# A reordered schedule in a token, attention and expert kernel: group 2's first steps, masks, gates, E products and layer 1 change their places

## The chip, the cores and the metric

One Trainium2 chip, one of its cores. The metric is the device time in microseconds (us) of one execution of the kernel, the median of the runs shown; a profiled execution of the same kernel gives the trace. Engines are written as in the trace: PE is TensorE's products and PEld its weight loads, DVE is VectorE, ACT is ScalarE, POOL is GpSimd, SP is SyncE.

## The reference

Eight images x of 64 channels, 128 time steps and 64 places are cut to patches, transformed, and projected to 1024 tokens of 64 numbers. Then comes a causal attention without softmax, with 8 heads, and a mixture of 8 experts of three layers with batch norms, each followed by a layer norm. Cut to what matters:

```python
h = tokens(x, W)                       # pad, patches of 16, stride 8, rfft, @ W.T: (8, 1024, 64)

qs = einsum('bti,hij->bhtj', h, Q)
Omega = einsum('bhtj,buj->bhtu', qs, h) * tril(ones)
es = einsum('hij,buj->bhui', E, h)
h = layernorm(h + einsum('bhtu,bhui->bti', Omega, es))

w = softmax(mean(h, axis=0) @ Wr + br)             # gates: (1024, 8)
z = relu(bn1(einsum('bfd,edh->bfeh', h, W1) + b1))
z = relu(bn2(einsum('bfeh,ehk->bfek', z, W2) + b2))
y = einsum('bfeh,ehd->bfed', z, Wo) + bo
h = layernorm(h + einsum('bfed,fe->bfd', y, w))
```

## The kernel before

Each engine has its own list of instructions, written out by hand in one function; the engines meet only at semaphores. All arithmetic is in 32-bit floats. An image pair fills the 128 partitions.

The work has three stages. **Tokens:** a small product of the tokenizer weight with the transform (`wg`, `dft_sb`) gives the patch weights `a_w`. Then eight token units (four image pairs, two halves each) multiply `x_sb` by `a_w`; ACT and DVE each copy half of a unit's result to `s_t` (`tokens(u)`, four copies an engine). Odd and even units use banks 4, 5 and 2, 3 in turn; the last one, unit 7, uses banks 6 and 7 (`r_bank` and `f_bank`). x comes in 16 pieces on SP's DMA queue, two image pairs at a time; all small inputs of this stage come on ACT's queue.

**Attention:** the causal product is done in 16 groups m of 256 tokens of one image pair (four column groups of four pairs), one per period. A group has `queries`, `inter` (queries by the running state of the tokens before), `scores` (within blocks of 64), `values`, `outputs` (by `e_c`, made of E), `residual` and `variance`; all but the last three come in two halves. DVE masks each half's scores into `o_sb`, ACT copies the values to `w_t`. `token_rows(m)` turns a group's tokens into rows (`s_tok`), `state(m)` multiplies them to the group's own state, DVE copies it to `st_sb`, and POOL adds it to the running state `g_sb`. Token rows use the upper half of `f_bank`, states the lower; `token_rows(m)` on PE waits for the copy of state m-1. The periods overlap: in period m PE also does the queries and the first scores of group m+1, state m+2, token rows m+3, and outputs, residual and variance of group m-1. The normalization of group m-1 is DVE's last work in the period. Groups 0 to 2 have their token rows, and groups 0 and 1 their states, ahead of the first period, between the token units.

The gates of the first half of the tokens are made inside the periods, counted from `HOOK` = 10: logits in period 10, ScalarE's exponent and DVE's gates in it, `gate_rows` in period 11, `bias_rows` in period 12, each through `f_bank`. SP writes the gates to memory and reads them back spread over partitions (`w_bc`).

**Experts:** 32 steps s, each `layer1`, ACT's `hidden1`, `layer2` and DVE's `hidden2`; layer 3 and the output norm once for four steps.

`keep_clock(n)` issues n products of a tile of zeros, of 512 columns, whose result nobody reads. Lines that the change touches: L756 is every product of PE (its helper `mm`), L331 to L348 are ACT's first DMAs, L515 the token copies on DVE, L525 the copies of token rows, L533 the copies of states, L543 the masks, L551 and L554 the normalization, L576 the gates, L400 the root, L949 the gate rows.

The PE order around the first token units, before:

```python
keep_clock(4)
pe.wait_ge(a_act, 2)
pe.wait_ge(a_dve, 2)
tokens(0)
tokens(1)
pe.wait_ge(const_loaded, 32)
```

`const_loaded` reaches 32 when both `dup` (masks, identity of 64, centering matrix `c_mat`) and `ident` have landed.

Of the kernel before, what the change touches and what calls it, by code (L numbers as in the profile page):

```python
# [35 lines left out]
def build(nc, x, tok_w, att_q, att_e, wr, br, w1, b1, g1, be1, m1, v1, w2, b2, g2, be2, m2, v2, wo, bo,  # L36
# [8 lines left out]
    with ctx:  # L45
# [282 lines left out]
        def _(act):  # L328
# [4 lines left out]
            act.dma_start(dup[:, :, :], dup_in).then_inc(const_loaded, 16)  # L333
            act.dma_start(ident[:, :], ident_in).then_inc(const_loaded, 16)
# [67 lines left out]

            def exponent(hf):
                act.wait_ge(lg_sub, hf + 1)
                nc.scalar.activation(ex[:, :, :], lg[:, :, :], ACT.Exp).then_inc(ex_done, 1)
# [23 lines left out]
            for m in range(NG):  # L429
# [17 lines left out]

            def hidden1(s):
                ep = s % EP
                for j in range(2):  # L450
                    act.wait_ge(z1_mm, 2 * s + j + 1)
                    if s >= 2:

                        act.wait_ge(z2_mm, 2 * (s - 2) + j + 1)
                    rows = scb[:, :, 0, :] if j == 0 else swp[:, :, :]
                    nc.scalar.activation(h1[:, s % 2, j, :], bank[z1_ring[(2 * s + j) % 4]][:, :], ACT.Relu,  # L456
                                         bias=rows[:, 1, ep:ep + 1], scale=rows[:, 0, ep:ep + 1]).then_inc(h1_done, 1)
# [37 lines left out]
        def _(dve):  # L495
            nc.vector.memset(warm[:, :], 0.0).then_inc(warm_zeroed, 1)
            for r in range(2):
# [6 lines left out]
                last.then_inc(a_dve, 1)  # L504
            dve.wait_ge(a_act, 2)
# [83 lines left out]
            dve.wait_ge(e_mm, 1)  # L589
            nc.vector.tensor_copy(e_c[:, :, :, :].rearrange("p a h d -> p (a h d)"), bank[r_bank][:, :]).then_inc(e_done, 1)  # L590
# [27 lines left out]
            token_rows(2)  # L618
            tokens(7)
            mask_scores(0, 0)  # L620
# [133 lines left out]
        def _(pe):  # L754
# [3 lines left out]
            def keep_clock(n):  # L758

                for _ in range(n):  # L760
                    mm(bank[unit_bank(1)][:, :], warm[:, 0:128], warm[:, :])

            pe.wait_ge(warm_zeroed, 1)
            keep_clock(3)
            pe.wait_ge(wg_loaded, 64)
# [110 lines left out]
            def outputs(m):  # L876
# [8 lines left out]
                else:  # L885
                    pe.wait_ge(bo_done, 1)
# [70 lines left out]
            keep_clock(4)  # L957
# [4 lines left out]
            pe.wait_ge(const_loaded, 32)  # L962
# [8 lines left out]
            pe.wait_ge(e_loaded, 32)  # L971
            for var in range(2):
                for hp in range(HP):
                    for half in range(2):
                        at = D * (HP * var + hp)
                        last = mm(bank[r_bank][ROWS[half], at:at + D], e_nat[:, hp, half ^ var, :], c_mat[0:64, :])
            last.then_inc(e_mm, 1)
# [8 lines left out]
            token_rows(2)  # L986
# [3 lines left out]

            for m in range(NG):
                if m + 1 < NG:
                    queries(m + 1, 0)
                if m + 1 < NG:
                    inter(m, 0)
                    scores(m, 1)
                else:
                    scores(m, 1)
                    inter(m, 0)
                values(m, 0)  # L1000
                if m == HOOK:
                    pe.wait_ge(st_done, m + 3)
                    logits(0, f_bank)
                if m == HOOK + 1:
                    pe.wait_ge(st_done, m + 3)
                    gate_rows(0, f_bank)
                if m == HOOK + 2:
                    pe.wait_ge(st_done, m + 3)
                    bias_rows(0, f_bank)
                if m + 1 < NG:  # L1010
                    queries(m + 1, 1)
                if m >= 1:
                    outputs(m - 1)
                    residual(m - 1)
# [167 lines left out]
```

## Time and profile before

| | |
|---|---|
| median of 3 runs | 358.07 us (357.09 to 358.5) |
| the profiled execution, its own time | 358.37 us |
| its span in the trace | 356.6 us |
| busy PE, PEld | 335.3 us (94%), 212.5 us (60%) |
| busy DVE, ACT, POOL | 185.6 us (52%), 164.1 us (46%), 57.1 us (16%) |
| mean granted clock of TensorE | 0.976 |

The profiled execution's own time is 1.8 us longer than its span, which runs from the first to the last instruction. A busy PE is not PE at its peak, as its products are pipelined. The granted clock is a share of full speed: 1.00 is 2.4 GHz and 0.50 is 1.2 GHz.

### The profile page before, as it was taken

What the parts mean: (1) busy time and instruction counts of PE and PEld (TensorE: products, weight loads), DVE (VectorE), ACT (ScalarE), POOL (GpSimd) and SP (SyncE); (2) the same over time, 40 slices, a digit from 0 to 9 for tenths busy, and PEclk for the clock granted to TensorE, in tenths of its full rate; (3) what the DMA queues carried; (4) which work ended last, traced back from release to release, by engine and by line L of the source; (5) the groups of instructions that cost most, each with busy time, mean ns of one, the idle gap of its engine ahead of it and who ended that gap; (6) DMA issues with size and microseconds to landing.
All of it is one profiled execution on the core that took longest, in us unless ns stands there. A gap on an engine that the chain in (4) does not pass through costs nothing.

```text
span 356.6 us, 10956 instructions
## 1 busy us (share of the span) xinstructions
PE 335.3 (94%) x4771; PEld 212.5 (60%) x4771; DVE 185.6 (52%) x302; ACT 164.1 (46%) x293; POOL 57.1 (16%) x129
## 2 busy tenths in 40 slices
PE   7999999668999999999999799998999999999993
PEld 4478997657777777777777476765443333333331
DVE  0322337333535555565445644545594666668663
ACT  1222464124444455544454544453665575556621
POOL 0000020400422222233232012200031001110100
PEclk9699999899999999999999899999999999999997
DMA  7999781001000000000000040000000220000001
GB/s 224 413 380 357 328 332 27 1 2 32 2 4 2 3 2 4 3 2 4 3 2 4 2 119 5 2 2 2 0 2 3 81 70 30 31 29 2 31 29 59
DMA packets 10626, 23.41 MB, mean 66 GB/s; under 512 B 4892, under 2 KB 7236, under 8 KB 9556
## 3 DMA queue, kind: packets, MB, share of 16 engines
q1 hardware_dynamic: 8098, 21.56, 16.8%
q10 hardware_dynamic: 2482, 1.16, 1.3%
q8 instruction: 38, 0.62, 0.7%
q14 instruction: 8, 0.07, 0.1%
HBM read 20.58 MB, written 2.13 MB: 64 GB/s over the span
## 4 chain that ended last, share of the span: by engine, by line
PE 88%; DVE 5%; issue 3%; DMA 1%; ACT 1%; SPq 0%; ACTq 0%
PE bank L756 86%; PE bank L1114 2%; DMA wg<-in_L_tok_W 1%; DVE s_t L515 1%; DVE h2w L697 1%; DVE rstd L551 1%; DVE o_sb L543 1%; PE bank L949 0%; ACT h L456 0%; ACT std L400 0%; DVE x_t L554 0%; DVE y_sb L705 0%; DVE var L711 0%; DVE o_ln L720 0%; ACT w_t L387 0%
## 5 line engine op out<-in xcount | busy, mean ns | idle before, releaser
L387 ACT ACTIVATE w_t<-bank 128x512 f32<-128x512 f32 x63 | 34.2, 595 | 59.5 <-PE bank L756 59.4
L756 PE MATMUL bank<-x_sb,a_w 64*64 64x256 f32 (+1 forms) x1024 | 58.5, 378 | 3.1 <-issue 3.1
L756 PEld LDWEIGHTS bank<-x_sb,a_w 64*64 64x64 f32 x1024 | 48.2, 136 | 12.0 <-issue 4.4
L697 DVE SCALAR_TENSOR_TENSOR h2w<-bank,nb,w_bc 128x512 f32<-128x512 f32 x64 | 44.8, 746 | 17.8 <-PE bank L756 17.4
L543 DVE TENSOR_TENSOR o_sb<-bank,dup 128x512 f32<-128x512 f32 x64 | 41.1, 684 | 24.4 <-PE bank L756 24.3
L515 DVE COPY s_t<-bank 64x256 f32<-64x256 f32 x32 | 19.4, 608 | 48.2 <-PE bank L756 47.9
L362 ACT ACTIVATE s_t<-bank 64x256 f32<-64x256 f32 x32 | 19.8, 618 | 51.4 <-PE bank L756 51.1
L456 ACT ACTIVATE h<-bank,scb 128x512 f32<-128x512 f32 x32 | 24.9, 777 | 31.5 <-PE bank L756 31.5
L756 PE MATMUL bank<-s_t,q_w 64*64 64x256 f32 x512 | 37.4, 391 | 0.0
L756 PE MATMUL bank<-h,w_s 64*64 64x512 f32 x256 | 36.7, 595 | 0.7 <-ACT std L400 0.4
L374 ACT ACTIVATE q_sb<-bank 128x512 f32<-128x512 f32 x64 | 34.9, 607 | 5.0 <-PE bank L756 4.9
L756 PE MATMUL bank<-q_sb,s_t 64*64 64x256 f32 x512 | 34.8, 377 | 2.3 <-DVE o_sb L543 2.3
L756 PE MATMUL bank<-x_t,w_s 64*64 64x512 f32 x256 | 35.1, 597 | 0.0
L756 PE MATMUL bank<-o_sb,s_tok 64*64 64x256 f32 x512 | 34.4, 377 | 0.3 <-PE bank L756 0.3
L756 PE MATMUL bank<-q_sb,g_sb 64*64 64x256 f32 x480 | 34.2, 383 | 0.0
L272 POOL TENSOR_TENSOR g_sb<-g_sb,st_sb 128x64 f32<-128x64 f32 x60 | 19.2, 320 | 92.8 <-DVE st_sb L533 63.8
L551 DVE RECIPROCAL rstd<-std 128x256 f32<-128x256 f32 x16 | 28.0, 1753 | 9.3 <-ACT std L400 9.3
L756 PE MATMUL bank<-w_t,e_c 128*64 128x256 f32 x256 | 31.8, 391 | 0.1
L756 PE MATMUL bank<-h2w,wo_c 128*64 128x512 f32 x128 | 29.2, 599 | 0.0
L756 PEld LDWEIGHTS bank<-s_t,q_w 64*64 64x64 f32 x512 | 25.4, 135 | 3.7 <-issue 1.4
L756 PEld LDWEIGHTS bank<-q_sb,s_t 64*64 64x64 f32 x512 | 21.8, 133 | 8.8 <-DVE o_sb L543 3.2
L533 DVE COPY st_sb<-bank 128x256 f32<-128x256 f32 x16 | 6.8, 424 | 37.2 <-PE bank L756 37.2
(105 smaller groups left out, 347.4 us busy)
## 6 DMA issues: line engine op xcount, KB each, us to landing
x_sb<-in_x SPq DMA_DIRECT2D x8, 1152.0 KB, 8.2
x_sb<-in_x SPq DMA_DIRECT2D x8, 896.0 KB, 11.2
w_bc<-w_dram SPq DMA_DIRECT2D x4, 512.0 KB, 6.7
result<-o_ln SPq DMA_DIRECT2D x8, 256.0 KB, 2.1
g_bc<-in_L_ffn_g ACTq DMA_DIRECT2D x1, 256.0 KB, 14.5
s_bc<-in_L_ffn_v ACTq DMA_DIRECT2D x1, 256.0 KB, 14.7
wg<-in_L_tok_W ACTq DMA_DIRECT2D x2, 72.0 KB
wg<-in_L_tok_W SPq DMA_DIRECT2D x2, 72.0 KB
```

The lines of the kernel that those rows point to most:

```text
L272: nc.gpsimd.tensor_tensor(g_sb[:, p, at + k, 0, :], g_sb[:, p, (at + k - 1) % (2 * KC), 0, :], st_sb[:, k, :], ALU.add).then_inc(g_own, 1)
L362: last = nc.scalar.activation(unit_rows(p, half, 0, c, dst), bank[unit_bank(u)][ROWS[c], 0:GT].rearrange("p (n v) -> p n v", n=4), ACT.Copy)
L374: nc.scalar.activation(q_sb[:, m % 2, j, 2 * xx:2 * xx + 2, :], bank[q_bank[j]][:, :].rearrange("p (a t) -> p a t", a=2), ACT.Copy).then_i ...
L387: nc.scalar.activation(dst, bank[w_bank[j]][:, :].rearrange("p (k h t) -> p k h t", k=2, h=HP), ACT.Copy).then_inc(w_done, 1)
L456: nc.scalar.activation(h1[:, s % 2, j, :], bank[z1_ring[(2 * s + j) % 4]][:, :], ACT.Relu, bias=rows[:, 1, ep:ep + 1], scale=rows[:, 0, ep ...
L515: last = nc.vector.tensor_copy(unit_rows(p, half, 1, c, dst), bank[unit_bank(u) + 1][ROWS[c], 0:GT].rearrange("p (n v) -> p n v", n=4))
L533: nc.vector.tensor_copy(st_sb[:, :, :], bank[f_bank][:, 0:GT].rearrange("p (k d) -> p k d", k=KC)).then_inc(state_done, 1)
L543: nc.vector.tensor_tensor(o_sb[:, hh % 2, h2, :].rearrange("p (a t) -> p a t", t=CH), bank[p_bank[h2]][:, :].rearrange("p (a t) -> p a t", ...
L551: nc.vector.reciprocal(rstd[:, :], std[:, :]).then_inc(rstd_done, 1)
L697: nc.vector.scalar_tensor_tensor(h2w[:, n % 2, j, ep, :], bank[z2_bank(s, j)][:, :], nb2[:, ep:ep + 1], w_bc[:, ep, cols], ALU.max, ALU.mu ...
L756: return nc.tensor.matmul(o, lhs_t, rhs, start=start, stop=stop, skip_group_check=True)
L1114: last = nc.tensor.transpose(bank[t_bank(n)][:, 128 * a:128 * a + 128], yv[:, a, :], ident[:, :])
```

## The change

Six things are moved; the arithmetic stays as it is.

1. ACT issues the two DMAs of E ahead of that of `ident`. PE makes the E products in front of token unit 0, after one clock-keeping product and ahead of two more, and waits there for E and both constants. DVE copies them to `e_c` ahead of the sum for the padding. A clock-keeping product of 256 columns is added ahead of the tokenizer weights.
2. Token rows 2 and state 2 move from the token stage into the first period, on PE and DVE. Token unit 7 loses its wait for the copy of token rows 2.
3. DVE masks the first scores ahead of its copies of token unit 7. The wait for those copies moves from `state(2)` to `token_rows(2)`.
4. The output weights' preparation on DVE comes later in the first period; the bias products move from the first period (`r_bank`) to period 9 (`f_bank`).
5. Gate rows and bias rows come one period later each (12 and 13).
6. Layer 1 of step 0 and its ScalarE step move into the last period, layer 1 of step 1 to the place that it had; in that period inter comes ahead of the second scores. ScalarE does the last group's root ahead of the hidden layer of step 2.

The diff, cut to its core (on PE the loop over groups also moved behind the definitions of the layers):

```diff
@@ scalar: DMAs @@
             act.dma_start(dup[:, :, :], dup_in).then_inc(const_loaded, 16)
+            for h2 in range(2):
+                act.dma_start(e_nat[:, :, h2, :],
+                              att_e[HP * h2:HP * h2 + HP].rearrange("hp i j -> i hp j")).then_inc(e_loaded, 16)
             act.dma_start(ident[:, :], ident_in).then_inc(const_loaded, 16)
...
             for h2 in range(2):
                 act.dma_start(q_w[0:64, :, h2, :],
                               att_q[HP * h2:HP * h2 + HP].rearrange("hp i j -> i hp j")).then_inc(q_loaded, 16)
-                act.dma_start(e_nat[:, :, h2, :],
-                              att_e[HP * h2:HP * h2 + HP].rearrange("hp i j -> i hp j")).then_inc(e_loaded, 16)
@@ scalar: periods and experts @@
-                if m == HOOK + 2:
+                if m == HOOK + 3:
                     bias_rows(0, f_bank)
...
+                if m == NG - 1:
+                    act.wait_ge(bn_step, 7)
+                    hidden1(0)
                 if m >= 1:
                     square(m - 1)
...
-            act.wait_ge(bn_step, 7)
-            hidden1(0)
+            hidden1(1)
             square(NG - 1)
             for s in range(NS):
                 n, ep = s // EP, s % EP
-                if s + 1 < NS:
-                    hidden1(s + 1)
                 if s == 0:
                     root(NG - 1)
+                elif s + 1 < NS:
+                    hidden1(s + 1)
@@ vector: tokens @@
+            dve.wait_ge(e_mm, 1)
+            nc.vector.tensor_copy(e_c[:, :, :, :].rearrange("p a h d -> p (a h d)"), bank[r_bank][:, :]).then_inc(e_done, 1)
             dve.wait_ge(a_act, 2)
             dve.wait_ge(a_dve, 2)
             nc.vector.tensor_reduce(a_pad[:, :], a_w[:, STRIDE:PATCH, :].rearrange("p t d -> p d t"), AX.X,
...
             tokens(3)
-            dve.wait_ge(e_mm, 1)
-            nc.vector.tensor_copy(e_c[:, :, :, :].rearrange("p a h d -> p (a h d)"), bank[r_bank][:, :]).then_inc(e_done, 1)
             states(0)
...
             tokens(6)
-            token_rows(2)
+            mask_scores(0, 0)
             tokens(7)
-            mask_scores(0, 0)
@@ vector: output_biases and periods @@
-                nc.vector.tensor_tensor(bo2[:, :, :], bank[r_bank][0:EXP, 0:D].unsqueeze(1).broadcast_to((EXP, 2, D)),
+                nc.vector.tensor_tensor(bo2[:, :, :], bank[f_bank][0:EXP, 0:D].unsqueeze(1).broadcast_to((EXP, 2, D)),
...
                 mask_scores(m, 1)
                 if m == 0:
-                    output_weights()
+                    token_rows(2)
+                if m == HOOK - 1:
+                    output_biases()
                 if m == HOOK:
                     logits(0, f_bank)
-                if m == HOOK + 1:
+                if m == HOOK + 2:
                     gate_rows(0, f_bank)
-                if m + 2 < NG:
+                if 1 <= m < NG - 2:
                     states(m + 2)
                 if m + 1 < NG:
                     mask_scores(m + 1, 0)
+                if m == 0:
+                    states(2)
                 if m + 3 < NG:
                     token_rows(m + 3)
                 if m == 0:
-                    output_biases()
+                    output_weights()
@@ tensor: waits @@
-            def keep_clock(n):
+            def keep_clock(n, columns=512):
...
             keep_clock(3)
+            keep_clock(1, 256)
             pe.wait_ge(wg_loaded, 64)
...
                 if u == NU - 1:
-                    pe.wait_ge(st_done, 3)
                     pe.wait_ge(par_done, 1)
                     pe.wait_ge(state_done, 2)
...
                 else:
-                    pe.wait_ge(bo_done, 1)
+                    pe.wait_ge(t_act, NU)          # outputs(0)
...
+                if m == 2:
+                    pe.wait_ge(t_dve, NU)          # token_rows(2)
...
-                if m == 2:
-                    pe.wait_ge(t_act, NU)          # state(2)
-                    pe.wait_ge(t_dve, NU)
@@ tensor: tokens @@
-            keep_clock(4)
+            keep_clock(1)
+            pe.wait_ge(const_loaded, 32)
+            pe.wait_ge(e_loaded, 32)
+            for var in range(2):
+                for hp in range(HP):
+                    for half in range(2):
+                        at = D * (HP * var + hp)
+                        last = mm(bank[r_bank][ROWS[half], at:at + D], e_nat[:, hp, half ^ var, :], c_mat[0:64, :])
+            last.then_inc(e_mm, 1)
+            keep_clock(2)
             pe.wait_ge(a_act, 2)
             pe.wait_ge(a_dve, 2)
             tokens(0)
             tokens(1)
-            pe.wait_ge(const_loaded, 32)
             tokens(2)
...
             queries(0, 1)
-            pe.wait_ge(e_loaded, 32)
...
             tokens(4)
...
             state(1)
-            token_rows(2)
             tokens(6)
             tokens(7)
             scores(0, 0)
@@ tensor: periods @@
+                else:
+                    layer1(0)
+                    inter(m, 0)
+                scores(m, 1)
                 values(m, 0)
+                if m == HOOK - 1:
+                    pe.wait_ge(wo_step, 4)
+                    pe.wait_ge(st_done, m + 3)
...
+                    last.then_inc(bo_mm, 1)
                 if m == HOOK:
                     pe.wait_ge(st_done, m + 3)
                     logits(0, f_bank)
-                if m == HOOK + 1:
+                if m == HOOK + 2:
                     pe.wait_ge(st_done, m + 3)
                     gate_rows(0, f_bank)
-                if m == HOOK + 2:
+                if m == HOOK + 3:
                     pe.wait_ge(st_done, m + 3)
                     bias_rows(0, f_bank)
                 if m + 1 < NG:
                     queries(m + 1, 1)
+                if m == 0:
+                    token_rows(2)
                 if m >= 1:
                     outputs(m - 1)
                     residual(m - 1)
-                if m + 2 < NG:
+                if 1 <= m < NG - 2:
+                    if m == HOOK - 1:
+                        pe.wait_ge(bo_done, 1)
...
                     state(m + 2)
                 inter(m, 1)
-                if m == 0:
-                    pe.wait_ge(wo_step, 4)
...
-                    last.then_inc(bo_mm, 1)
                 if m + 1 < NG:
                     scores(m + 1, 0)
+                if m == 0:
+                    state(2)
                 values(m, 1)
...
-            layer1(0)
+            layer1(1)
             outputs(NG - 1)
             residual(NG - 1)
             for s in range(NS):
                 n, ep = s // EP, s % EP
-                if s + 1 < NS:
+                if s >= 1 and s + 1 < NS:
                     layer1(s + 1)
```

## Rows read from the trace of the kernel before

**Rows 1.** The page's costliest groups: out<-in, shapes, count; busy us, mean ns

```profile
L756 PE MATMUL bank<-w_t,e_c 128*64 128x256 f32 x256 | 31.8, 391 | 0.1
```

**Rows 2.** Waits of PE: who waited for whom, us, times, longest

```profile
PE bank L756 <- DVE st_sb L533: 4.1, 1, 4.1
...
PE bank L949 <- DVE gate L576: 2.2, 1, 2.2
```

**Rows 3.** Timeline of the first 16 us: start, us, engine, what, idle time before

```profile
2.13 0.45 ACTq L334 DMA_DIRECT2D ident<-in_ident  x1
...
9.01 6.63 PE L756 MATMUL bank<-warm 128*128 128x512 f32 x8
...
15.56 0.42 PEld L756 LDWEIGHTS bank<-x_sb,a_w 64*64 64x64 f32 x12 [0.94 <-issue]
```

**Rows 4.** DMA issues: count, KB each, us from issue to landing

```profile
ident<-in_ident ACTq DMA_DIRECT2D x1, 64.0 KB, 8.4
```

**Rows 5.** DMA, 6 to 10 us: queue's packets, MB, engines' share; an issue

```profile
q10 hardware_dynamic: 141, 0.06, 5.6%
...
x_sb<-in_x SPq DMA_DIRECT2D x1, 896.0 KB, 22.6
```

**Rows 6.** DMA, 10 to 14 us

```profile
q1 hardware_dynamic: 252, 1.67, 100.1%
```

**Rows 7.** DMA, 14 to 19 us

```profile
q1 hardware_dynamic: 250, 1.94, 96.9%
q10 hardware_dynamic: 245, 0.06, 5.6%
```

**Rows 8.** Five stretches: us, busy (instructions) of PE, PEld, DVE, ACT, POOL; granted clock

```profile
9.00:14.90 5.90, 5.90 (x11) 2.52 (x8) 3.33 (x9) 2.20 (x8) 0.00 (x0) 0.50 1.02 423
66.20:69.50 3.30, 3.30 (x45) 3.30 (x45) 0.00 (x0) 0.00 (x0) 2.80 (x8) 0.50 0.01 2
71.00:74.30 3.30, 3.30 (x68) 3.30 (x64) 0.00 (x0) 0.00 (x0) 0.00 (x0) 1.00 0.02 5
100.00:190.00 90.00, 90.00 (x1648) 66.64 (x1642) 49.74 (x74) 44.57 (x92) 24.25 (x63) 1.00 0.01 3
```

**Rows 9.** Timeline of PE's weight loads, 44 to 90 us

```profile
45.47 1.23 PEld L756 LDWEIGHTS bank<-dup,e_nat 64*64 64x64 f32 x32
46.56 6.72 PEld L756 LDWEIGHTS bank<-x_sb,a_w 64*64 64x64 f32 x128
...
60.81 0.89 PEld L756 LDWEIGHTS bank<-s_tok 64*64 64x64 f32 x16
65.96 0.59 PEld L756 LDWEIGHTS bank<-dup,s_t 64*64 64x64 f32 x11 [4.25 <-DVE st_sb L533]
...
78.25 6.45 PEld L756 LDWEIGHTS bank<-x_sb,a_w 64*64 64x64 f32 x125 [3.49 <-issue]
...
84.82 0.95 PEld L756 LDWEIGHTS bank<-q_sb,s_t 64*64 64x64 f32 x15
```

**Rows 10.** Timeline of the first period, PE and DVE

```profile
85.52 2.48 DVE L515 COPY s_t<-bank 64x256 f32<-64x256 f32 x4 [7.34 <-PE bank L756]
...
89.38 0.64 PEld L756 LDWEIGHTS bank<-q_sb,s_t 64*64 64x64 f32 x16 [2.24 <-DVE o_sb L543]
...
90.53 1.29 DVE L543 TENSOR_TENSOR o_sb<-bank,dup 128x512 f32<-128x512 f32 x2 [1.20 <-PE bank L756]
...
96.10 0.13 PEld L756 LDWEIGHTS bank<-s_t,q_w 64*64 64x64 f32 x1
```

**Rows 11.** Timeline around the gate rows, 200 to 208 us

```profile
200.78 0.42 DVE L554 TENSOR_TENSOR x_t<-bank,rstd 128x256 f32<-128x256 f32 x1
...
202.22 0.33 PEld L949 LDWEIGHTS bank<-ident,gate 128*8 128x8 f32 x4 [2.64 <-issue]
...
207.26 0.14 PEld L756 LDWEIGHTS bank<-s_t,dup 64*64 64x64 f32 x2 [0.39 <-issue]
```

**Rows 12.** PE's weight loads at the experts' start, 253 to 257 us

```profile
256.94 0.19 PEld L756 LDWEIGHTS bank<-h,w_s 64*64 64x64 f32 x5 [1.22 <-issue]
```

More of the change, by code:

```diff
@@ L401, in root, with hidden1 @@
                                      bias=eps_ln[:, :]).then_inc(std_done, 1)
+            def hidden1(s):
+                ep = s % EP
+                for j in range(2):
+                    act.wait_ge(z1_mm, 2 * s + j + 1)
+                    if s >= 2:
+                        act.wait_ge(z2_mm, 2 * (s - 2) + j + 1)
+                    rows = scb[:, :, 0, :] if j == 0 else swp[:, :, :]
+                    nc.scalar.activation(h1[:, s % 2, j, :], bank[z1_ring[(2 * s + j) % 4]][:, :], ACT.Relu,
+                                         bias=rows[:, 1, ep:ep + 1], scale=rows[:, 0, ep:ep + 1]).then_inc(h1_done, 1)
             def exponent(hf):
@@ L446, in _ @@
                     root(m - 1)
[L448 to L457, printed above, removed]
             def out_square(n):
@@ L756, in mm @@
                 return nc.tensor.matmul(o, lhs_t, rhs, start=start, stop=stop, skip_group_check=True)
[L758 removed]
+            def keep_clock(n, columns=512):
                 for _ in range(n):
[L761 removed]
+                    mm(bank[unit_bank(1)][:, 0:columns], warm[:, 0:128], warm[:, 0:columns])
             pe.wait_ge(warm_zeroed, 1)
             keep_clock(3)
+            keep_clock(1, 256)
             pe.wait_ge(wg_loaded, 64)
@@ L970, in _ @@
             queries(0, 1)
-            pe.wait_ge(e_loaded, 32)
[L972 to L977, printed above, removed]
             tokens(4)
@@ L989, in _ @@
             scores(0, 0)
[L991 to L1003, printed above, removed]
-                if m == HOOK + 1:
-                    pe.wait_ge(st_done, m + 3)
-                    gate_rows(0, f_bank)
-                if m == HOOK + 2:
[L1008 to L1014, printed above, removed]
-                if m + 2 < NG:
-                    if m == HOOK:
-                        pe.wait_ge(lg_done, 1)
-                    if m == HOOK + 1:
-                        pe.wait_ge(gt_done, 1)
-                    if m == HOOK + 2:
-                        pe.wait_ge(wbo_done, 1)
-                    state(m + 2)
-                inter(m, 1)
-                if m == 0:
-                    pe.wait_ge(wo_step, 4)
-                    for ep in range(EP):
-                        last = mm(bank[r_bank][0:EXP, 0:D], bb[:, EXP * ep:EXP * ep + EXP], wo_c[:, ep, :], start=(ep == 0),
-                                  stop=(ep == EP - 1))
-                    last.then_inc(bo_mm, 1)
-                if m + 1 < NG:
-                    scores(m + 1, 0)
-                values(m, 1)
-                if m >= 1:
-                    variance(m - 1)
-                if m + 3 < NG:
-                    token_rows(m + 3)
             def layer1(s):
@@ L1115, in out_rows @@
                 last.then_inc(yt_mm, 1)
-            layer1(0)
+            for m in range(NG):
+                if m + 1 < NG:
+                    queries(m + 1, 0)
+                    inter(m, 0)
+                else:
+                    layer1(0)
+                    inter(m, 0)
+                scores(m, 1)
+                values(m, 0)
+                if m == HOOK - 1:
+                    pe.wait_ge(wo_step, 4)
+                    pe.wait_ge(st_done, m + 3)
+                    for ep in range(EP):
+                        last = mm(bank[f_bank][0:EXP, 0:D], bb[:, EXP * ep:EXP * ep + EXP], wo_c[:, ep, :], start=(ep == 0),
+                                  stop=(ep == EP - 1))
+                    last.then_inc(bo_mm, 1)
+                if m == HOOK:
+                    pe.wait_ge(st_done, m + 3)
+                    logits(0, f_bank)
+                if m == HOOK + 2:
+                    pe.wait_ge(st_done, m + 3)
+                    gate_rows(0, f_bank)
+                if m == HOOK + 3:
+                    pe.wait_ge(st_done, m + 3)
+                    bias_rows(0, f_bank)
+                if m + 1 < NG:
+                    queries(m + 1, 1)
+                if m == 0:
+                    token_rows(2)
+                if m >= 1:
+                    outputs(m - 1)
+                    residual(m - 1)
+                if 1 <= m < NG - 2:
+                    if m == HOOK - 1:
+                        pe.wait_ge(bo_done, 1)
+                    if m == HOOK:
+                        pe.wait_ge(lg_done, 1)
+                    if m == HOOK + 2:
+                        pe.wait_ge(gt_done, 1)
+                    if m == HOOK + 3:
+                        pe.wait_ge(wbo_done, 1)
+                    state(m + 2)
+                inter(m, 1)
+                if m + 1 < NG:
+                    scores(m + 1, 0)
+                if m == 0:
+                    state(2)
+                values(m, 1)
+                if m >= 1:
+                    variance(m - 1)
+                if m + 3 < NG:
+                    token_rows(m + 3)
+            layer1(1)
             outputs(NG - 1)
```

## The prediction, written before the changed kernel had run

> **What bounds the kernel now.** I read the page first, then the waits of TensorE, then the timeline around each of its long waits, and last the DMA view of the first 20 us. In the long middle TensorE is busy all the time: from 100 to 190 us it is busy 90 of 90 us, at 54.6 ns an instruction (90 us by 1648), so a block of 16 takes 0.87 us [rows 8]. An operation of another engine that it doesn't wait for costs nothing there. What can be won are TensorE's own idle stretches, and what can be lost is a new one. Its waits name two of them: 4.1 us for the copy of state 1, 2.2 us for the gates [rows 2]. The timeline adds a third of the kind (3.49 us of idle before the weights of token unit 7) and a fourth (2.24 us before the second scores) [rows 9, 10]. Ahead of them stands the start: token unit 0 starts at 15.56 us, straight after eight passes of the clock-keeping products, which took 6.63 us at a granted clock of 0.50 [rows 3, 8].
>
> **The start: what the E products wait for.** They go ahead of token unit 0 and wait for both halves of E, for the constants and for the identity. On ACT's queue the two E transfers now stand ahead of the identity. Before, the identity was issued at 2.13 us and landed 8.4 us later, at 10.5 [rows 3, 4]; E was read only at 45.47 us [rows 9]. What does the queue give at that time? All 16 DMA engines are busy with x on SP's queue (q1), and ACT's queue (q10) gets one packet for each packet of x: 245 against 250 between 14 and 19 us [rows 7]. Between 6 and 10 us q10 moved 141 packets, which is the identity's 128 rows and about 13 more [rows 5]. A half of E is four heads of 64 rows, so 256 packets if each row is one; with the identity's 128 the train has 640, and some 45 more by the same surplus: 685. Now the whole train follows from 6 us: 141 are through at 10, 544 are left. From 10 to 14 us x moves 252 packets, 63 per us, and q10 can have as many: 292 left at 14 us [rows 6]. After that 49 per us (245 by 5): 6.0 us more [rows 7]. The identity lands at about 20 us, with the tail of the slowest engine 20.3; my bounds are 19.5 and 21.5.
>
> A page of the Trainium skill speaks against this count: "DMA: Bandwidth & Descriptors", section "Queues, rings and completion order", has an engine drain a whole packet of some 9 to 17 descriptors from one ring before it turns to the next; E would then be through in few turns. The row shows one for one by its own count of packets, so I keep that rule as a rival.
>
> TensorE has then been idle since the single clock-keeping product ended near 10.7 us (9.01 and two passes of 0.83). The E products took 1.09 us at full clock (45.47 to 46.56) [rows 9]. At a granted clock of 0.50 a stretch of 3.3 us held 45 instructions against 68 at 1.00, so half clock runs at 0.66 of the pace: 1.65 us [rows 8]. The two clock-keeping products after them are four passes, 3.3 us at the pace of 6.63 us for eight, half that at full clock [rows 3]. So 2.8 us at full clock, 5.0 at half. After the 4.1 us idle the clock was at half for at least 3.3 us [rows 2, 8], and here the idle time is longer, so I take 4.8: token unit 0 starts at 25.1 us in place of 15.56, **+9.5**. Bounds: 19.5 + 2.8, which is +6.7, and 21.5 + 5.0 with 1 us of slow token products after it, +12. The other work of the start waits with TensorE; later x pieces are asked for by the same token units and so move along. The E products leave their old place: **-1.1**. Their copy on VectorE (e_c) has nothing queued behind it that token unit 0 needs; the sum for the padding, which it holds back, is read only at the end of unit 1, 13 us later. The 256-column product ahead of the tokenizer weights fills an idle stretch and costs nothing; if the weights were sooner, at most its two passes of half length, 0.8 us.
>
> **Token phase.** Before, token rows 2 waited for state 1's copy, which waited behind token unit 5's copies and the batch-norm steps; then unit 7 waited for the copy of token rows 2, behind unit 6's copies. Now units 6 and 7 follow state 1 directly, and what unit 7 still waits for (state 1's copy, ready before 65.96) is earlier. State 1's products end at 61.70 (60.81 + 0.89); unit 6 at unit 4's 6.72 us ends at 68.45; unit 7 at its own 6.57 (78.25 to 84.82) at 75.0. The first scores thus start at 75.0 in place of 84.82: **-9.8** [rows 9]. This holds the two idle stretches, the half clock in unit 6 (66.2 to 69.5 us) [rows 8], and token rows 2, which are paid for later. A bound from below: if unit 6 kept a slow stretch, its 45 against 68 instructions cost 1.1 us [rows 8].
>
> **First period.** Before, from the first scores to the next queries' start it took 11.28 us (84.82 to 96.10) [rows 9, 10]. Now with the first scores at 0: the masks start 1.15 us after scores start (89.38 to 90.53) and take 1.29 [rows 10], so they end at 2.5, and VectorE turns only then to unit 7's copies (2.48 us, to 5.0). TensorE: scores, queries and the half inter block end at 2.2; second scores 2.55 to 3.4; values to 4.3; queries to 5.2; token rows 2, whose wait on unit 7's copies (5.0) is over, half a block, to 5.7; inter to 6.7 after a wait of 0.15 for ScalarE; next scores from 6.95 (they wait for ScalarE's query copies); state 2 and values to 9.2; token rows 3 wait for state 2's copy, behind the next masks, until 9.9, and end at 10.4. So four small waits (0.35, 0.15, 0.25, 0.7) in place of the 2.24: **-0.9**, between 0 and -2.2. The output weights go to VectorE's idle time after token rows 3. The bias products (four, eight instructions of 54.6 ns, and a pause of 0.39 as it stands before other reads of fresh data [rows 8, 11]) come in period 9 instead: **+0.8**; their VectorE step there ends before state 11 is due.
>
> **Gates.** Before, the gate rows waited until 202.22 for the gates, behind a normalization that ended at 201.2; then queries and outputs ran at half clock and the residual started at 207.26 [rows 2, 11]. Now that period has no gate rows. Outputs still wait for the same normalization (200.78 + 0.42), start at 201.25 and take 2.0 (31.8 us by 16) [rows 1]: residual at 203.25, 4.0 earlier. The gate rows return a period later at 0.6 (an estimate: twice the 0.33 us of their weight loads at 202.22) and the pause of 0.39: net **-3.0** [rows 11]. Bounds -2 and -3.6. The gates' DMAs start some 9 us later, and are read 40 us after that.
>
> **Last period.** Layer 1 of step 0 fills waits for ScalarE and VectorE in period 15; layer 1 of step 1 takes its place in the wait for the last value copy. After the last residual layer 2 follows at once, ScalarE is free for the root, and layer 2 of step 1, which sat 1.22 us before 256.94 for that root [rows 12], starts that much earlier: **-1.2**, between 0 and -2.
>
> **Sum**, against the profiled execution (358.37 us, its span 356.6): 358.4 + 9.5 - 1.1 - 9.8 - 0.9 + 0.8 - 3.0 - 1.2 = 352.7. The median of the runs is 0.3 lower: **352.4 us**. With the start's bounds 349.6 to 354.9, with the other terms' 349 to 356.
>
> **Rivals.**
> *E is there early.* If the E rows cost ACT's queue few turns, all has landed by 12.5 us; with 2.8 to 5.0 us behind it token unit 0 starts at 15.5 to 17.5, and the time is 343 to 345. For it: rows of 256 bytes are small. Against it: the one-for-one count [rows 7]. Chance 0.12.
> *E is served behind x (the other side).* The last piece of the first x half was in flight for 22.6 us, to about 28 [rows 5]. If the ACT queue's last transfer comes through only then, token unit 0 starts at 33, +17.5, and the time is about 360. It decides once the identity lands after 26 us. Against it again one for one. Chance 0.12: slower in 0.10, the same in 0.02.
> *The first period gets a new wait* because unit 7's copies stand behind the masks: token rows 2 or the second masks late by those 2.48 us [rows 10]: 355. Chance 0.09.
> *The clock stays at half through unit 0* after ten idle microseconds: 6.72 by 0.66 is 3.4 us more [rows 8, 9]: 356. Chance 0.09; the same in 0.05 of this and the last together.
>
> The forecast has 0.58, with 349 to 356. A measurement of this kernel tells about 0.5% (1.8 us) from no change. Faster by more: 0.58 + 0.12 + 0.13 = 0.83; within: 0.07; slower: 0.10. The range of 346 to 357.5 leaves out most of the early case and the late one.
>
> **What would show it.** In the changed trace: an idle TensorE from about 11 to 20 us that a DMA ends, half clock after it, token unit 0 at 25; no idle time from state 1 to the first scores, 13.3 us later; second scores without the 2.24; no wait of the gate rows and full clock through the gates; layer 2 of step 1 without 1.2 us of idle. I am wrong if the E products start before 17 us or after 24, or if the token units get a wait that I do not have.

## The result: faster by 0.8%, where 1.6% had been forecast

The changed kernel takes 355.27 us (median of 7 runs, 354.42 to 355.91), the kernel before in the same rounds 358.5 us (7 runs, 357.09 to 359.87). The ratio is 0.9919 with a 95% interval of 0.9897 to 0.9941: 2.1 to 3.7 us were won. The forecast had 352.4 us, 2.9 us lower. The profiled execution took 355.43 us, its span is 353.6 us (before 356.6).

The page of the changed kernel, TensorE's busy time and the clock in 40 slices:

```profile
PE 332.1 (94%) x4771; PEld 210.7 (60%) x4771; DVE 185.5 (52%) x302; ACT 164.2 (46%) x293; POOL 57.3 (16%) x129
...
PEclk9658999999999999999999999999999999999997
```

Apart from the last slice the clock now dips in one place alone, slices 2 to 4 (8.8 to 35 us). TensorE's waits in the changed kernel (who waited for whom: us, times, longest):

```profile
PE bank L762 <- DMA ident<-in_ident: 12.2, 1, 12.2
...
PE bank L762 <- DVE st_sb L538: 0.4, 1, 0.4
```

Against [rows 2], the 4.1 us for the copy of state 1 and the 2.2 us for the gates are gone, and a wait of 12.2 us for a DMA stands in their place. It is at the start; the timeline there, to be held against [rows 3] and, for the E products, the first line of [rows 9]:

```profile
2.14 1.36 ACTq L335 DMA_DIRECT2D e_nat<-in_L_attn_E  x2
3.54 0.88 ACTq L337 DMA_DIRECT2D ident<-in_ident  x1
...
21.92 1.79 PEld L762 LDWEIGHTS bank<-dup,e_nat 64*64 64x64 f32 x32 [13.00 <-DMA ident<-in_ident]
...
23.82 3.78 PE L762 MATMUL bank<-warm 128*128 128x512 f32 x4
...
27.53 0.31 PEld L762 LDWEIGHTS bank<-x_sb,a_w 64*64 64x64 f32 x8 [1.50 <-issue]
```

Token unit 0 starts at 27.53 us in place of 15.56. The granted clock in this stretch (us, PE busy and count, clock, DMA share, GB/s), where [rows 8] had 0.50 only until the products of the start ended:

```profile
18.00:21.00 3.00, 0.00 (x0) 0.50 1.01 404
21.00:24.00 3.00, 2.08 (x33) 0.50 1.02 386
24.00:27.00 3.00, 3.00 (x4) 0.50 1.04 374
27.00:30.00 3.00, 3.00 (x37) 0.68 0.73 229
```

The idle TensorE is granted 1.2 GHz, and keeps it through the E products, the clock-keeping products and the head of unit 0, for 7.0 us after work is back. The DMA queues in this time, and the identity's whole way from issue to landing (packets, MB, share; KB and us), answering to [rows 4 to 7]:

```profile
ident<-in_ident ACTq DMA_DIRECT2D x1, 64.0 KB, 18.3
...
q10 hardware_dynamic: 139, 0.04, 3.9%
...
q1 hardware_dynamic: 218, 1.50, 95.7%
q10 hardware_dynamic: 217, 0.05, 6.6%
...
q1 hardware_dynamic: 264, 1.91, 96.1%
q10 hardware_dynamic: 263, 0.08, 6.8%
```

The single q10 row is 6 to 10 us, the pairs are 10 to 14 and 14 to 19 us. The two queues go one for one to within a packet. Last the weight loads of the later stages, against [rows 9 to 12]:

```profile
58.09 3.00 PEld L762 LDWEIGHTS bank<-x_sb,a_w 64*64 64x64 f32 x54
...
86.89 0.99 PEld L762 LDWEIGHTS bank<-q_sb,s_t 64*64 64x64 f32 x16
...
89.75 0.64 PEld L762 LDWEIGHTS bank<-q_sb,s_t 64*64 64x64 f32 x16 [0.51 <-DVE o_sb L548]
...
96.67 0.43 PEld L762 LDWEIGHTS bank<-dup,s_t 64*64 64x64 f32 x12 [0.85 <-DVE st_sb L538]
96.97 0.13 PEld L762 LDWEIGHTS bank<-s_t,q_w 64*64 64x64 f32 x1
...
200.23 0.80 PEld L762 LDWEIGHTS bank<-o_sb,s_tok 64*64 64x64 f32 x16
...
202.77 1.52 PEld L762 LDWEIGHTS bank<-w_t,e_c 128*64 128x64 f32 x16 [0.68 <-ACT w_t L388]
...
211.90 0.31 PEld L955 LDWEIGHTS bank<-ident,gate 128*8 128x8 f32 x4 [0.39 <-issue]
...
238.99 0.18 PEld L762 LDWEIGHTS bank<-sq,dup 64*64 64x64 f32 x2
...
253.99 0.24 PEld L762 LDWEIGHTS bank<-h,w_s 64*64 64x64 f32 x8 [0.77 <-issue]
```

From unit 4 (58.09) to the first scores (86.89) there is no idle time any more; the gate rows wait 0.39 us where they waited 2.64; layer 2 of step 1 waits 0.77 where it waited 1.22. The values ahead of the gates (200.23) and the last period (238.99) began in the kernel before at

```profile
198.78 0.80 PEld L756 LDWEIGHTS bank<-o_sb,s_tok 64*64 64x64 f32 x16
...
240.94 0.18 PEld L756 LDWEIGHTS bank<-sq,dup 64*64 64x64 f32 x2
```

Cut at the same instructions in both traces, the span divides so (us, changed less before):

| stage | predicted | measured | from which instructions |
|---|---|---|---|
| to the start of unit 0 | +9.5 | +12.0 | 27.53 less 15.56 |
| unit 0 to unit 4, without the E products | 0 | +0.65 | 30.56 against 31.00 less 1.09 |
| E products moved | -1.1 | -1.1 | 45.47 to 46.56 before |
| unit 4 to first scores | -9.8 | -9.5 | 28.80 against 38.26 |
| first scores to the queries of the next period | -0.9 | -1.2 | 10.08 against 11.28 |
| from there to the values ahead of the gates | +0.8 | +0.6 | 103.26 (to 200.23) against 102.68 (to 198.78) |
| from there into the last period | -3.0 | -3.4 | 38.76 (to 238.99) against 42.16 (to 240.94) |
| from there to layer 2 of step 1 | -1.2 | -1.0 | 15.00 against 16.00 |

The rest differs by under 0.1 us. The sum is -3.0, as the spans say. All stages but the start are within 0.4 us of their terms.

### The profile page after: what moved, and what is told of

It is laid out like the page before. It is cut to its first block, busy times and chain, and to the rows that moved or that the text cites. A ratio compares the mean times of both kernels' runs of the same rounds, so it can differ in the third digit from the quotient of the medians.

```text
span 353.6 us, 10957 instructions
## 1 busy us (share of the span) xinstructions
PE 332.1 (94%) x4771; PEld 210.7 (60%) x4771; DVE 185.5 (52%) x302; ACT 164.2 (46%) x293; POOL 57.3 (16%) x129
## 4 chain that ended last, share of the span: by engine, by line
PE 87%; DMA 5%; DVE 4%; issue 1%; ACT 1%; ACTq 1%; DVEq 0%
PE bank L762 85%; DMA ident<-in_ident 5%; PE bank L1072 2%; DVE h2w L703 1%; DVE rstd L556 1%; DVE o_sb L548 1%; ACTq L335 0%; ACT w_t L388 0%; PE bank L955 0%; ACTq L331 0%; DVE x_t L559 0%; DVE y_sb L711 0%; DVE var L717 0%; DVE o_ln L726 0%; ACT h L412 0%
## 5 line engine op out<-in xcount | busy, mean ns | idle before, releaser
L762 PE MATMUL bank<-x_sb,a_w 64*64 64x256 f32 (+1 forms) x1024 | 57.3, 374 | 0.0
L548 DVE TENSOR_TENSOR o_sb<-bank,dup 128x512 f32<-128x512 f32 x64 | 41.1, 684 | 26.6 <-PE bank L762 26.5
L762 PEld LDWEIGHTS bank<-x_sb,a_w 64*64 64x64 f32 x1024 | 47.0, 134 | 9.7 <-issue 2.0
L520 DVE COPY s_t<-bank 64x256 f32<-64x256 f32 x32 | 19.3, 602 | 34.1 <-PE bank L762 33.7
L762 PEld LDWEIGHTS bank<-o_sb,s_tok 64*64 64x64 f32 x512 | 22.1, 133 | 6.1 <-issue 0.6
## 6 DMA issues: line engine op xcount, KB each, us to landing
g_bc<-in_L_ffn_g ACTq DMA_DIRECT2D x1, 256.0 KB, 14.2
```

What stands on the lines that cost most here:

```text
L520: last = nc.vector.tensor_copy(unit_rows(p, half, 1, c, dst), bank[unit_bank(u) + 1][ROWS[c], 0:GT].rearrange("p (n v) -> p n v", n=4))
L548: nc.vector.tensor_tensor(o_sb[:, hh % 2, h2, :].rearrange("p (a t) -> p a t", t=CH), bank[p_bank[h2]][:, :].rearrange("p (a t) -> p a t", ...
L762: return nc.tensor.matmul(o, lhs_t, rhs, start=start, stop=stop, skip_group_check=True)
```

## The experiments

**The start undone.** The changed kernel with E's transfers, products and copy where they were:

```diff
-            keep_clock(1)
-            pe.wait_ge(const_loaded, 32)
-            pe.wait_ge(e_loaded, 32)
...
-            keep_clock(2)
+            keep_clock(4)
```

> The changed kernel with its first item undone: E's DMAs behind the query weights, the E products between units 3 and 4, four clock-keeping products, no 256-column one. Theory (the late identity costs 12.0 us ahead of unit 0 and 0.65 us in it, and nothing else of the change was mis-sized): TensorE starts unit 0 at 15.6 us again, and the time is 355.3 - 12.6 + 1.1 = 343.8 us. Rival (the other items won less than their stretches show, because a late start hid a wait for x in units 4 to 7): those units wait, and the time is 346 to 350 us.

Measured: 342.17 us (340.43 to 343.81, 4 runs), ratio 0.9556 (0.9498 to 0.9614). All the rest of the change is worth 16 us, and E first takes 13 of them back. It is 1.6 us less than expected. In its profile unit 0 starts at 14.16 us and not at 15.56, because the clock came back within the eight passes; the 1.4 us are no part of the change.

**The start alone.** The kernel before with E moved ahead (transfers, products, copy, and the clock-keeping products around them), and nothing else:

```diff
+            for h2 in range(2):
+                act.dma_start(e_nat[:, :, h2, :], ...).then_inc(e_loaded, 16)
             act.dma_start(ident[:, :], ident_in).then_inc(const_loaded, 16)
```

> The kernel before with the first item of the change alone. Theory: unit 0 starts at 27.5 us, the rest is as before without the E products in the middle: 358.5 + 12.6 - 1.1 = 370.0 us. Rival (part of the delay is taken up by the idle stretches ahead of units 6 and 7): 366 us or less.

Measured: 371.21 us (370.04 to 372.53, 4 runs), ratio 1.038 (1.0312 to 1.0449). Its waits:

```profile
PE bank L757 <- DMA ident<-in_ident: 11.5, 1, 11.5
PE bank L757 <- DVE st_sb L536: 4.1, 1, 4.1
```

Unit 0 starts at 27.19 us, so the wait is there without the other parts, the old wait for state 1 beside it. The traced execution, at 370.04 us, agrees with the expected sum; the median is 1.2 us above it, as two of the four took 372.4 us. To within that, the start's price adds to the rest.

**E ahead of x.** The changed kernel with the two E transfers on SP's queue, ahead of the first x piece:

```diff
-            for h2 in range(2):
-                act.dma_start(e_nat[:, :, h2, :], ...).then_inc(e_loaded, 16)
...
+            for h2 in range(2):
+                sp.dma_start(e_nat[:, :, h2, :], ...).then_inc(e_loaded, 16)
             for p in range(PAIRS):
```

> The changed kernel with E's two DMAs on SP's queue, ahead of the x pieces, instead of on ACT's queue ahead of the identity. Theory (E and the identity are late because their packets take turns with those of x): E lands by 9 us, the identity at 10.5 us as before, the E products start at once, unit 0 at about 16 us: 355.3 - 12.0 + 0.5 = 343.8 us, or 343.2 if unit 0 is not slow either. Rival (rows of 256 bytes take long on any queue): E lands at 16 us or later, 350 to 355 us.

Measured: 340.18 us (339.94 to 344.0, 4 runs), ratio 0.9526 (0.9459 to 0.9594). The weight loads of its E products and unit 0:

```profile
10.54 1.61 PEld L762 LDWEIGHTS bank<-dup,e_nat 64*64 64x64 f32 x32 [0.76 <-issue]
...
15.98 0.31 PEld L762 LDWEIGHTS bank<-x_sb,a_w 64*64 64x64 f32 x8 [1.50 <-issue]
```

No DMA wait is left. Order and products are those of the changed kernel; only E's queue differs (and the identity no longer has E ahead of it), and 15 us go. So the loss is the wait for the rows on ACT's queue, not the E products' new place. The traced execution, at 344.0 us the longest of the four, shows 11.4 of them, near the expected 343.8; its granted clock was 0.50 from 12 to 15 us. The other three took 340 us and have no trace; their mean granted clock was 0.996 to 0.998, against 0.985.

**The identity not awaited.** The changed kernel with the identity on a semaphore of its own, awaited only at the parameter transpose; the E products then wait for the constants and E alone:

```diff
-            act.dma_start(ident[:, :], ident_in).then_inc(const_loaded, 16)
+            act.dma_start(ident[:, :], ident_in).then_inc(ident_loaded, 16)
...
-            pe.wait_ge(const_loaded, 32)
+            pe.wait_ge(const_loaded, 16)
```

> The changed kernel with the identity on a semaphore of its own: the E products wait for the masks' constants and for E, and the identity is waited for only ahead of the parameters' transpose. Theory (the train of rows is served one for one with x, and the identity is its last part): E lands at 18.8 us as in the changed kernel, TensorE resumes 3.1 us earlier, 352.2 us. Rival (the wait has another cause that ends near 21.9 us whatever is at the end of the queue): 355.3 us.

Measured: 351.89 us (351.1 to 352.17, 4 runs), ratio 0.9826 (0.9755 to 0.9897).

```profile
18.60 1.81 PEld L763 LDWEIGHTS bank<-dup,e_nat 64*64 64x64 f32 x32 [9.73 <-issue]
...
24.24 0.31 PEld L763 LDWEIGHTS bank<-x_sb,a_w 64*64 64x64 f32 x8 [1.50 <-issue]
```

The 128 rows of the identity, which the E products do not read, cost 3.3 us of the start: 18.60 against 21.92.

**Without the clock-keeping products behind E.**

```diff
             last.then_inc(e_mm, 1)
-            keep_clock(2)
             pe.wait_ge(a_act, 2)
```

> The changed kernel without the two clock-keeping products behind the E products. Theory (after the long idle stretch the clock comes back some 7 us after work resumed, whichever work it is): unit 0 starts at 23.8 us in place of 27.5, at half clock until 28.9 us, which costs it 1.7 us: about 2.5 us faster, 352.8 us. Rival (the clock-keeping products bring the clock back, and token products alone do not or do it later): all of unit 0 at half clock, 3.4 us, and the time is within 0.5 us of 355.3.

Measured: 352.19 us (351.86 to 352.61, 4 runs), ratio 0.9837 (0.979 to 0.9885). Weight loads, then the clock:

```profile
21.82 1.78 PEld L762 LDWEIGHTS bank<-dup,e_nat 64*64 64x64 f32 x31 [12.66 <-DMA ident<-in_ident]
...
23.38 15.00 PEld L762 LDWEIGHTS bank<-x_sb,a_w 64*64 64x64 f32 x253
```

```profile
23.00:26.00 3.00, 3.00 (x41) 0.50 1.05 392
26.00:29.00 3.00, 3.00 (x56) 0.90 0.92 281
```

Unit 0 starts 4.1 us sooner than in the changed kernel and runs some 3 us at 1.2 GHz, at 41 instructions in 3 us, where 64 run from 29 to 32 us. It loses about 1 us there, and 3.1 remain won. The clock was back at 26.6 us, 4.8 us after work resumed, where 7 had been expected. So token products brought the clock back no later than products on zeros did, and are work besides.

**The token stage alone.** The kernel before with group 2's token rows and states in the first period and the masks moved, E and gates as they were. On TensorE:

```diff
             state(1)
-            token_rows(2)
             tokens(6)
...
+                if m == 0:
+                    token_rows(2)
                 if m >= 1:
                     outputs(m - 1)
...
+                if m == 0:
+                    state(2)
                 values(m, 1)
```

> The kernel before with the second and third item alone: token rows 2 and state 2 in the first period, masks ahead of the last token copies; output weights and bias products stay where they were. Theory: the first scores come 9.5 us earlier, and the first period, where TensorE now waits about 1.6 us for the output weights behind the moved copies, is some 0.8 us longer: 358.5 - 9.5 + 0.8 = 349.8 us. Rival (the stretch ahead of units 6 and 7 was held by x as well): 353 us or more.

Measured: 346.54 us (344.73 to 347.54, 4 runs), ratio 0.9678 (0.9613 to 0.9743), 3.3 us better than expected. Its weight loads:

```profile
13.92 13.35 PEld L759 LDWEIGHTS bank<-x_sb,a_w 64*64 64x64 f32 x253 [0.76 <-issue]
...
44.92 6.72 PEld L759 LDWEIGHTS bank<-x_sb,a_w 64*64 64x64 f32 x128
...
73.44 0.99 PEld L759 LDWEIGHTS bank<-q_sb,s_t 64*64 64x64 f32 x16
...
191.34 0.33 PEld L950 LDWEIGHTS bank<-ident,gate 128*8 128x8 f32 x4 [2.63 <-issue]
```

From unit 4 to the first scores it is 28.52 us, -9.7 against before, which is the term. From there to the end 272.3 against 271.8. Another 1.6 us are the start again, which this kernel has in common with the one before: unit 0 at 13.92 in place of 15.56. The traced execution, at 347.54 us, is the longest of the four; the 1.0 us from it to the median has no trace. The same stretch of clock-keeping products (12 to 15 us) has in this kernel, and in the one before:

```profile
12.00:15.00 3.00, 3.00 (x25) 1.00 1.03 419
```

```profile
12.00:15.00 3.00, 3.00 (x4) 0.51 1.04 424
```

So this start has a spread of its own by when the clock comes back: unit 0 begins at 15.56, 14.16 and 13.92 us in the three traces that have it. The profile before has the longest of the three.

**The gates as before.** The changed kernel with gate rows and bias rows one period earlier, on all three engines:

```diff
-                if m == HOOK + 2:
+                if m == HOOK + 1:
                     gate_rows(0, f_bank)
```

> The changed kernel with gate rows and bias rows in periods 11 and 12 again. Theory (the stretch cost its idle time and the half clock after it): TensorE waits 2.2 us for the gates, runs at half clock for some 3 us, 355.3 + 3.6 = 358.9 us. Rival (idle time alone counts, the half clock costs nothing in a period whose other waits are as long): 355.3 + 2.2 less the 0.4 that outputs waited anyway, 357.1 us.

Measured: 356.49 us (355.88 to 357.41, 10 runs), ratio 0.9955 (0.9926 to 0.9984); only 1.2 us over the changed kernel, and not the 358.9 expected. The wait of the gate rows is back in full, but what follows it is not what followed it before:

```profile
202.77 0.33 PEld L955 LDWEIGHTS bank<-ident,gate 128*8 128x8 f32 x4 [2.63 <-issue]
```

```profile
204.00:208.00 4.00, 4.00 (x69) 1.00 0.15 31
```

and in the kernel before:

```profile
200.00:204.00 4.00, 1.79 (x20) 0.83 0.00 0
204.00:208.00 4.00, 4.00 (x50) 0.74 0.20 61
```

The same idle time, and the clock falls behind it in one trace and not in the other. Each kernel has one trace, so these two alone do not show whether the kernel or the execution decides. From the values ahead of the gates into the last period it is 42.16 us before, 40.57 here, 38.76 in the changed kernel: by these traces the gates' place is worth 1.8 us, and the fall of the clock another 1.6 when it comes. (That the medians differ by less than 1.8 is the start again: in this execution the values ahead of the gates begin 0.9 us sooner than in the changed kernel.)

**E ahead of x and no clock-keeping products behind E**, both edits as shown above, together.

> The changed kernel with E on SP's queue ahead of x and without the two clock-keeping products behind the E products. Theory: the E products end at 12.2 us, unit 0 starts at once or when its x has landed, about 13 us, at half clock until about 15 to 17: 1.5 us less than with the clock-keeping products (340.2 us), 338.7. Rival (token products alone do not bring the clock back in that time): unit 0 is slow throughout, 3.4 us, 341 us or more.

Measured: 339.67 us (339.5 to 339.71, 4 runs), ratio 0.9491 (0.9434 to 0.9547): the fastest of all, 19.3 us under the kernel before in its own rounds (358.98 us) and 15.6 under the median of the changed one. Weight loads and clock:

```profile
9.34 1.01 PEld L762 LDWEIGHTS bank<-dup,e_nat 64*64 64x64 f32 x32 [0.76 <-issue]
12.44 5.63 PEld L762 LDWEIGHTS bank<-x_sb,a_w 64*64 64x64 f32 x108 [2.08 <-issue]
```

```profile
9.00:12.00 3.00, 1.49 (x33) 1.00 1.01 423
12.00:15.00 3.00, 2.53 (x48) 1.00 1.02 401
```

Here the clock is full in both stretches, and no half clock comes where the expectation had one. With E read at 9.34 us the first token products wait for x itself, so they could not start sooner in this order:

```profile
PE bank L762 <- DMA x_sb<-in_x: 2.0, 1, 2.0
```

By the medians, 0.5 us are gained over the run with the clock-keeping products (340.18), not the 1.5 expected.

**The same kernel once more**, as the ground for the next two, which ran with it.

> The kernel with E's transfers ahead of x and without the two clock-keeping products, once more, as the quiet ground for the next two: 339.67 us before, so 339.2 to 340.2 us now. If this start can also fall into the half clock, as the start of the kernel before can, single executions some 1.5 to 4 us longer appear among them.

Measured: 340.28 us (339.58 to 341.73, 4 runs), ratio 0.951 (0.9466 to 0.9554). The execution of 341.73 is the profiled one, and its clock is 0.77 from 12 to 15 and 0.66 from 15 to 18 us: this start is not free of the fall either.

**On it, the gates as before**, the edit shown above for the gates:

> The same kernel with gate rows and bias rows one period earlier, as before the change. Theory from the gates run: the wait of 2.6 us is there and costs 0.9 to 1.2 us net where the clock is still granted in full after it, 3.0 to 3.6 us where it falls: single executions of 340.6 to 340.9 or of 342.7 to 343.3 us. The prediction's own term (the clock always falls): 342.7 us, all of them. Rival (the move is worth nothing where the start is undisturbed): 339.7 us.

Measured: 344.63 us (341.52 to 345.87, 4 runs), ratio 0.9614 (0.9553 to 0.9674). The profiled execution is the one of 341.52:

```profile
187.87 0.33 PEld L955 LDWEIGHTS bank<-ident,gate 128*8 128x8 f32 x4 [2.64 <-issue]
```

The full clock behind the wait again, and from the values ahead of it to the end 155.16 us (184.44 to 339.6) against 153.33 (186.47 to 339.8) without the edit: 1.8 us, as in the run before it. The other three took 344.57 to 345.87, 4.3 to 5.6 over the ground's median; a fall behind the gates (1.6) and one at the start (about 2) on top of the 1.8 would make 5.4. Their mean granted clocks, 0.982 to 0.986 against 0.996 in the traced one, say that they spent some 7 to 10 us more at half clock (an estimate: twice the missing share of their spans); where, no trace shows, so the two falls are argued, not shown. All four executions lie above the ranges expected for them. The rival of no worth falls.

**On it, the last period as before**, on TensorE and ScalarE:

```diff
                 else:
-                    layer1(0)
-                    inter(m, 0)
-                scores(m, 1)
+                    scores(m, 1)
+                    inter(m, 0)
...
-            layer1(1)
+            layer1(0)
             outputs(NG - 1)
```

> The same kernel with layer 1 behind the last period, as before the change. Theory: the 1.0 to 1.2 us that the last period gained come back, 340.7 to 340.9 us. Rival (the last period fills waits that ScalarE sets again further on): no change, 339.7 us.

Measured: 342.4 us (340.91 to 342.88, 4 runs), ratio 0.9552 (0.9501 to 0.9603). Its weight loads have the waits of before back:

```profile
226.53 0.64 PEld L760 LDWEIGHTS bank<-q_sb,s_t 64*64 64x64 f32 x16 [0.93 <-DVE o_sb L546]
...
241.20 0.24 PEld L760 LDWEIGHTS bank<-h,w_s 64*64 64x64 f32 x8 [1.22 <-issue]
```

From the start of the last period to the end of the span it takes 115.60 us (225.20 to 340.8) against 114.57 (225.23 to 339.8) on the ground: 1.0 us, the term. The medians differ by 2.1 us, more than the stretch can carry. The rest is put down to the starts, which vary by as much (339.58 to 341.73 us on the ground); that is argued, not shown.

## Why the prediction was wrong

**The step that failed is the size of the start**, +9.5 us, which measured +12.6: 12.0 to the start of unit 0, and 0.65 in the token units behind it, where the sum had slow products only in its upper bound (+12). Both the identity's landing and the whole term lie beyond their stated bounds (21.5 us, +12). This is all of the missing 2.7 us and a little more; the other terms together came out 0.4 us better than predicted. The mechanism was the one forecast, idle TensorE until the identity lands, then work at half clock; its size was not. Three parts of it were too small:

- *The landing*, 20.3 us predicted with its tail, 21.9 measured: +1.6. The rate was nearly right by the end (139 + 217 + 263 = 619 packets through at 19 us, against 638 by the prediction), though not the steps. From 10 to 14 us I let q10 have x's 252 packets [rows 6]; but those were x's packets beside only 2 of q10 in the same stretch:

```profile
q10 hardware_dynamic: 2, 0.00, 0.0%
```

With both queues full each turn of one lengthens the round of the other, and x itself fell to 218. What the count lacked is the tail. By their sizes in the trace, the identity's last row of 512 bytes started at 21.0 us, behind 713 packets of ACT's queue since 6 us, not 685: 541 of them are rows of 256 bytes, 29 more than E has, so rows of transfers issued behind the identity had gone ahead of its last ones. From that row's start to the landing it took another 0.9 us, in which the queue's count reached 757. The identity-not-awaited run prices the last 128 rows at 3.3 us.
- *The products behind it*, 4.8 us predicted, 5.6 measured (21.92 to 27.53). All of them ran at half clock, for which the prediction had 5.0; the other 0.6 is the pace there: 1.9 for E (1.65 predicted) and 3.7 to unit 0 (3.3 predicted).
- *Unit 0*, 0 predicted; from unit 0 to unit 4, 0.65 measured. The clock came back at 28.9 us, so 1.3 us of it was at half clock, which at 0.66 of the pace costs about 0.5; the rest has no cause shown.

**The rivals.** E is not there early: its rows and the identity's took turns with x's, at 217 to 218 and 263 to 264 of the packets that the profile counts. Equal counts alone could also come from groups of rows taking turns with groups, but the trace's single packets show turns of one row: four x rows end between 10.388 and 10.392 us, four rows of 256 bytes start between 10.385 and 10.389, and four x rows between 10.399 and 10.403. The small rows take 18 ns each, the x rows behind them 368. The Trainium skill ("DMA: Bandwidth & Descriptors", section "Queues, rings and completion order") has an engine drain a whole packet, typically some 9 to 17 descriptors, from one ring before it turns to the next. This trace disagrees. E is not served behind x either: the identity landed at 21.9 us, and the last x piece of the first half, issued after 6 us and 22.7 us under way, only past 28. The half clock through unit 0 came in its first 1.3 us and cost 0.65 us at most, not 3.4. The first period got no new wait beyond the small ones: 0.51, 0.34 and 0.85 us stand where 0.35, 0.25 and 0.7 were worked out. That the measured 355.3 us is near the 355 and 356 of the last two rivals is chance.

**Token phase** (-9.5 for -9.8), shown alone by its own run at -9.7: right. **First period**, **bias products** and **last period**: right within 0.3 us; the last was shown by undoing it, the other two by their stretches of the trace alone. **Gates** (-3.4 for -3.0): right in this execution, but in part by luck. The prediction took the half clock behind the wait as the wait's fixed price. It came in the traces of the kernel before and of its two variants with the old gates (the start alone, the token stage alone), and in neither of the two gates runs on the changed kernel. Whether that hangs on the kernel or on the execution is open: the executions of one kernel do differ in their mean granted clock (0.968 to 0.977 in the first gates run), but only one of each has a trace. What the move gives without the fall is 1.8 us, in both.

The median of before also holds the start's spread. Against an execution whose eight passes had the clock back early (unit 0 at 13.9 to 14.2 us, as in two of the traces) the changed start stands some 1.5 us worse still.

## What to carry to other kernels

A small load that the first work needs goes ahead of the bulk load on the bulk load's own queue, as it was worth 15 us here. Beside it on another queue, each of its rows took turns with one large row, and 640 rows of 256 to 512 bytes took until 21.9 us. Count what a wait names, too; a constant that the first products do not read cost 3.3 us because it shared a semaphore. And where the profile shows a dip of the clock behind an idle stretch, price the idle time and the dip apart, for in two of five traces the second did not come.

## What the runs showed of the hardware that was not expected

- After 12.2 us of idle TensorE the granted clock stayed at 1.2 GHz for 7.0 us of work (21.9 to 28.9 us), with PE busy all the while. In the four other traces with this stall it was back 4.8 to 7.1 us after work resumed, soonest in the one without the clock-keeping products. Those, put there to bring it back, cost 3.1 us more than they gave.
- The same idle stretch of 2.6 us before the gate rows was followed by 1.2 GHz in the traces of three kernels (granted over 4 us: 0.74 in the kernel before, 0.73 in the start alone, 0.60 in the token stage alone) and by the full clock in those of two others.
- With both queues loaded, x's own packets fell from 63 to 54.5 per us (252 and 218 in 4 us): small rows on one queue take turns from the large rows of the other.
